# Layer 2's output projection as three rounded products by groups of four heads, one normalisation moved to GpSimd, and layer 3's score halves issued together

### What is the reference?

```python
qh = _split_heads(jnp.einsum('bnq,qi->bni', x, Wq))
kh = _split_heads(jnp.einsum('bmc,ci->bmi', context, Wk))
vh = _split_heads(jnp.einsum('bmc,ci->bmi', context, Wv))
sim = jnp.einsum('hid,hjd->hij', qh, kh) * SCALE
mean = jnp.mean(sim, axis=-1, keepdims=True)
sim = (sim - mean) * ATTN_MATRIX_SCALE + mean
attn = jax.nn.softmax(sim, axis=-1)
out = jnp.einsum('hij,hjd->hid', attn, vh)
...
return jnp.einsum('bni,iq->bnq', out, Wout) + bout
```

### What does the change do?

In layer 2, Wout and the heads' outputs are split into high and low parts too, so that the projection is three rounded products for each head. It is done for four heads at a time (two parts to a chunk, two tiles in each of two steps), and the two parts are added by VectorE. psO is now read by ScalarE (high part) and then by VectorE (low part), where VectorE alone copied it. The first of a unit's four divisions goes from ScalarE to GpSimd. Wout's split is made ahead of the units. In layer 3 the second half of a quad's scores is issued right behind the first, ahead of the side work.

```diff
                 act.wait_ge(q_in, 16)
                 nc.scalar.activation(Wq[0][:, :, :], Wqf[:, :, :], ACT.Copy).then_inc(q_hi, 1)
+                act.wait_ge(o_in, 16)
+                nc.scalar.activation(Wout[0][:, :, :], Wof[:, :, :], ACT.Copy).then_inc(Wo_hi, 1)
...
-OUT_RING = 12
+OUT_RING = 5
+PARTS = 2
+HP = H2 // PARTS
...
-YSTEPS = range(2, 2 + TPC)
+YSTEPS = {2: (0, 1), 3: (2, 3)}
...
-                if what == "s" and part == 1 and u >= H2 and u % H2 in YSTEPS:
-                    order.append(("y", u // H2 - 1, u % H2 - YSTEPS.start))
-    return order + [("y", ALL_CHUNKS - 1, t) for t in range(TPC)]
+                if what == "s" and part == 1 and u >= HP:
+                    order += [("y", u // HP - 1, t) for t in YSTEPS.get(u % HP, ())]
+    return order + [("y", UNITS // HP - 1, t) for t in range(TPC)]
...
+                    def normalise_first(u):
+                        n = score_tile(u, 0)
+                        pool.wait_ge(rinv_done, n + 1)
+                        nc.gpsimd.tensor_scalar(prob[:, u % 2 * TPC, :], prob[:, u % 2 * TPC, :], rinv[:, n % NS:n % NS + 1], None,
+                                                ALU.mult).then_inc(norm0_done, 1)
...
-                        pe.wait_ge(norm_done, score_tile(u + 1, 0))
+                        pe.wait_ge(norm_done, (TPC - 1) * (u + 1))
+                        pe.wait_ge(norm0_done, u + 1)
...
-                    def project_out(c, t):
-                        bank = take("y", c, t)
-                        pe.wait_ge(o_done, (c + 1) * H2)
-                        for h in range(H2):
-                            last = nc.tensor.matmul(bank[:, 0:C], outT[:, (c * H2 + h) % OUT_RING, t * P:(t + 1) * P], Wout[:, h, :],
-                                                    start=(h == 0), stop=(h == H2 - 1))
+                    def project_out(part, t):
+                        bank = take("y", part, t)
+                        pe.wait_ge(o_done, (part + 1) * HP)
+                        for u in range(part * HP, (part + 1) * HP):
+                            last = mm3(nc, bank[:, 0:C], [z[:, u % OUT_RING, t * P:(t + 1) * P] for z in outT],
+                                       [z[:, u % H2, :] for z in Wout], u % HP == 0, u % HP == HP - 1)
...
+                    def out_high(u):
+                        if not 0 <= u < UNITS:
+                            return
+                        act.wait_ge(pv_ps, block(u + 1, 0))
+                        if u >= OUT_RING:
+                            act.wait_ge(y_ps, TPC * ((u - OUT_RING) // HP + 1))
+                        nc.scalar.activation(outT[0][:, u % OUT_RING, :], psO[:, :], ACT.Copy).then_inc(o_hi, 1)
...
                         p_high(s_ - 2, 4)
                         q_high(s_ + 1)
                         next_x_high(s_ - 1)
-                        normalise_p(s_, 0)
                         p_high(s_ - 1, 0)
+                        out_high(s_ - 2)
...
-                        dve.wait_ge(pv_ps, block(u + 1, 0))
-                        if u >= OUT_RING:
-                            dve.wait_ge(y_ps, TPC * ((u - OUT_RING) // H2 + 1))
-                        nc.vector.tensor_copy(outT[:, u % OUT_RING, :], psO[:, :]).then_inc(o_done, 1)
+                        dve.wait_ge(o_hi, u + 1)
+                        nc.vector.tensor_tensor(outT[1][:, u % OUT_RING, :], psO[:, :], outT[0][:, u % OUT_RING, :].bitcast(F32),
+                                                ALU.subtract).then_inc(o_done, 1)
...
             if u + 1 < len(quads):
-                order.append(("s", *quads[u + 1], 0))
+                order += [("s", *quads[u + 1], z) for z in range(2)]
             spent += weight[i] * 0.5
             put = take_until(side, put, spent / sum(weight))
-            if u + 1 < len(quads):
-                order.append(("s", *quads[u + 1], 1))
             order.append(("pv", *quads[u]))
```

More of the change, by code:

```diff
@@ L643, in keys_and_values2 @@
         Wqf = s.sb("Wqf", [P, CT, INNER])
+        Wof = s.sb("Wof", [P, H2, C])
+        o_in, Wo_hi = s.sem("o_in"), s.sem("Wo_hi")
         kf = s.sb("kf", [P, 2, J])
@@ L660, in _ @@
                 sp.dma_start(Wqf[:, :, :], io["Wq2"].rearrange("(k p) d -> p k d", p=P)).then_inc(q_in, 16)
-                sp.dma_start(Wout[:, :, :], io["Wout"].rearrange("(h p) e -> p h e", p=P)).then_inc(w_in, 16)
+                sp.dma_start(Wof[:, :, :], io["Wout"].rearrange("(h p) e -> p h e", p=P)).then_inc(o_in, 16)
                 sp.dma_start(w["bout"][:, :], io["bout"].partition_broadcast(P)).then_inc(w_in, 16)
@@ L664, in _ @@
                 sp.dma_start(w["ident"][:, :], io["ident"]).then_inc(w_in, 16)
-                sp.wait_ge(w_in, 64)
+                sp.wait_ge(w_in, 48)
             @block.gpsimd
@@ L722, in _ @@
                 nc.vector.tensor_tensor(Wq[1][:, :, :], Wqf[:, :, :], Wq[0][:, :, :].bitcast(F32), ALU.subtract)
+                dve.wait_ge(Wo_hi, 1)
+                nc.vector.tensor_tensor(Wout[1][:, :, :], Wof[:, :, :], Wout[0][:, :, :].bitcast(F32), ALU.subtract)
                 for i, (j, rows, n) in enumerate(pieces):
@@ L763, in layer2 @@
                  V=[keep.sb(f"V{i}", [P, JT, INNER], F32R) for i in range(2)],
-                 Wout=keep.sb("Wout", [P, H2, C]), bout=keep.sb("bout", [P, C]), ident=keep.sb("ident", [P, P]),
+                 Wout=[keep.sb(f"Wout{i}", [P, H2, C], F32R) for i in range(2)], bout=keep.sb("bout", [P, C]), ident=keep.sb("ident", [P, P]),
                  nhalf=keep.sb("nhalf", [P, 1]), xs=keep.sb("xs", [P, NT, C]))
@@ L774, in layer2 @@
             pT = [s.sb(f"pT{i}", [P, PT_RING, CHUNK], F32R) for i in range(2)]
-            outT = s.sb("outT", [P, OUT_RING, CHUNK])
+            outT = [s.sb(f"outT{i}", [P, OUT_RING, CHUNK], F32R) for i in range(2)]
             y = xn
-            NS = CHUNKS * H2 * TPC
+            NS = 4 * TPC
             nmax = s.sb("nmax", [P, NS])
@@ L796, in layer2 @@
             y_ps = s.sem("y_ps")
-            pv_ps, o_done = s.sem("pv_ps"), s.sem("o_done")
+            pv_ps, o_hi, o_done, norm0_done = s.sem("pv_ps"), s.sem("o_hi"), s.sem("o_done"), s.sem("norm0_done")
             y_done, st_done, veps_done, rstd_done, ln_done = (
@@ L855, in _ @@
                         residuals(c)
[L856 to L859, removed]
+                    for u in range(UNITS):
+                        normalise_first(u)
+                        if u >= H2 and u % H2 == HP:
+                            roots(u // H2 - 1)
+                        if u >= H2 and u % H2 == HP + 2 and u // H2 + 1 < ALL_CHUNKS:
+                            residuals(u // H2 + 1)
+                    roots(ALL_CHUNKS - 1)
                 @blk.tensor
@@ L1013, in chunk_out @@
                     def chunk_out(u):
-                        if H2 <= u < UNITS and u % H2 in YSTEPS:
-                            residual(u // H2 - 1, u % H2 - YSTEPS.start)
-                        if H2 <= u < UNITS and u % H2 == YSTEPS.stop:
+                        if HP <= u < UNITS:
+                            for t in YSTEPS.get(u % HP, ()):
+                                residual(u // HP - 1, t)
+                        if H2 <= u < UNITS and u % H2 == HP + 1:
                             layer_norm(u // H2 - 1)
@@ L1044, in head_out, with residual @@
                             return
-                        dve.wait_ge(pv_ps, block(u + 1, 0))
-                        if u >= OUT_RING:
-                            dve.wait_ge(y_ps, TPC * ((u - OUT_RING) // H2 + 1))
-                        nc.vector.tensor_copy(outT[:, u % OUT_RING, :], psO[:, :]).then_inc(o_done, 1)
-                    def residual(c, t):
+                        dve.wait_ge(o_hi, u + 1)
+                        nc.vector.tensor_tensor(outT[1][:, u % OUT_RING, :], psO[:, :], outT[0][:, u % OUT_RING, :].bitcast(F32),
+                                                ALU.subtract).then_inc(o_done, 1)
+                    def residual(part, t):
+                        c = part // PARTS
                         n = c * TPC + t
                         i = n % NT
-                        dve.wait_ge(y_ps, n + 1)
+                        dve.wait_ge(y_ps, part * TPC + t + 1)
                         dve.wait_ge(xb_done, TPC * (c + 1))
-                        nc.vector.tensor_tensor(y[:, i, :], ring[at["y", c, t] % RING][:, 0:C], xn[:, i, :], ALU.add).then_inc(y_done, 1)
-                        dve.wait_ge(y_done, n + 1)
+                        if part % PARTS > 0:
+                            dve.wait_ge(y_done, (part - 1) * TPC + t + 1)
+                        nc.vector.tensor_tensor(y[:, i, :], ring[at["y", part, t] % RING][:, 0:C], xn[:, i, :], ALU.add).then_inc(y_done, 1)
+                        if part % PARTS < PARTS - 1:
+                            return
+                        dve.wait_ge(y_done, part * TPC + t + 1)
                         nc.vector.bn_stats(stats[:, i, :], y[:, i, :]).then_inc(st_done, 1)
@@ L1101, in _ @@
```

(2 more changed lines are left out.)

### What did one profiled run look like?

How to read it: one execution, slowest core, us unless ns; L and a number is a source line. 1 busy time by engine, 2 the same in 40 slices (tenths; PEclk the granted TensorE clock), 3 DMA queues, 4 the chain that set the end, 5 groups by cost and what they waited for, 6 DMA issues and landing times. The chain is left out here.

```text
span 2274.1 us, 36337 instructions
## 1 busy us (share of the span) xinstructions
PE 1984.8 (87%) x13220; PEld 1479.6 (65%) x13220; DVE 1424.8 (63%) x3108; ACT 1181.0 (52%) x2121; POOL 349.1 (15%) x450
## 2 busy tenths in 40 slices
PE   8899868999999999999935888888888988739996
PEld 6788737888888888888823444444444443426775
DVE  1577646767677676776634566666666666327776
ACT  0344426868777786777611455555555545412231
POOL 0222200000000000000022012122030020114455
PEclk9899979999999999999966899999989888859998
DMA  4102030000000000000023213122221221040110
GB/s 144 56 22 72 20 113 10 10 1 19 15 6 19 1 20 1 10 10 1 10 82 56 48 29 57 29 66 39 48 48 23 35 35 42 1 136 29 56 38 28
DMA packets 69214, 84.60 MB, mean 37 GB/s; under 512 B 15064, under 2 KB 60208, under 8 KB 68784
## 3 DMA queue, kind: packets, MB, share of 16 engines
q1 hardware_dynamic: 67904, 81.56, 14.6%
q10 hardware_dynamic: 1136, 0.73, 0.1%
HBM read 40.04 MB, written 16.78 MB: 25 GB/s over the span
## 5 line engine op out<-in xcount | busy, mean ns | idle before, releaser
L1784 DVE TENSOR_REDUCE soft_mx<-soft_bank 128x1 f32<-128x512 f32 (+3 forms) x640 | 377.4, 631 | 142.8 <-PE soft_bank L1530 110.6
L1680 ACT ACTIVATE soft_pT<-soft_psS 128x1024 f32<-128x1024 f32 (+3 forms) x384 | 301.4, 811 | 182.7 <-PE soft_psS L1561 139.8
L1032 DVE TENSOR_TENSOR attn_pT<-attn_ring,attn_pT 128x512 fp32r<-128x512 f32 (+1 forms) x320 | 218.5, 683 | 134.2 <-ACT attn_pT L962 134.0
L962 ACT ACTIVATE attn_pT<-attn_ring 128x512 fp32r<-128x512 f32 (+1 forms) x320 | 193.8, 606 | 135.9 <-PE attn_ring L910 68.9
L1520 PE MATMUL soft_bank<-keep_ks,soft_qs 48*128 48x512 f32 (+3 forms) x768 | 162.5, 443 | 101.6 <-DVE soft_mx L1784 79.5
L1010 DVE TENSOR_REDUCE attn_nmax<-attn_psS 128x1 f32<-128x616 f32 x256 | 203.5, 795 | 53.8 <-PE attn_psS L83 51.9
L1520 PEld LDWEIGHTS soft_bank<-keep_ks,soft_qs 48*128 48x128 f32 x768 | 75.8, 198 | 213.7 <-DVE soft_mx L1784 147.2
L952 ACT ACTIVATE attn_prob<-attn_prob,attn_rinv 128x616 f32<-128x616 f32 x256 | 203.6, 830 | 0.0
L943 ACT ACTIVATE attn_prob<-attn_psS,attn_nmax 128x616 f32<-128x616 f32 x256 | 199.9, 785 | 3.9 <-DVE attn_nmax L1010 3.4
L910 PE MATMUL attn_ring<-keep_ident,attn_prob 128*128 128x128 f32 (+1 forms) x1280 | 191.2, 272 | 1.0 <-DVE attn_pT L1032 0.6
L1575 PE MATMUL soft_psO<-soft_pT,keep_V 128*32 128x512 f32 (+3 forms) x1536 | 183.6, 553 | 2.3 <-ACT soft_pT L1680 2.3
(11 more groups left out here) (298 smaller groups left out, 4248.8 us busy)
## 6 DMA issues: line engine op xcount, KB each, us to landing
soft_qs<-soft_qk SPq DMA_DIRECT2D x192, 64.0 KB, 2.3
keep_ks<-soft_qk SPq DMA_DIRECT2D x192, 64.0 KB, 2.4
x_layer<-attn_xn SPq DMA_DIRECT2D x12, 512.0 KB, 2.9
keep_xs<-x_layer SPq DMA_DIRECT2D x5, 1024.0 KB, 5.6
fold_x_all<-in_x SPq DMA_DIRECT2D x4, 1024.0 KB, 13.0
keep_xT<-in_xT SPq DMA_DIRECT2D x4, 1024.0 KB, 6.5
x_attended<-keep_xs SPq DMA_DIRECT2D x8, 512.0 KB, 3.2
keep_x<-x_attended SPq DMA_DIRECT2D x4, 1024.0 KB, 5.6
```

The lines of the kernel that those rows point to most:

```text
L962: nc.scalar.activation(pT[0][0:rows, g % PT_RING, :], ring[at["p", u, j] % RING][0:rows, :], ACT.Copy).then_inc(p_hi, 1)
L1032: nc.vector.tensor_tensor(pT[1][0:rows, g % PT_RING, :], ring[at["p", u, j] % RING][0:rows, :], pT[0][0:rows, g % PT_RING, :].bitcast(F32) ...
L1680: nc.scalar.activation(pT[:, (2 * u + z) % 4, :, 0:wd], psS[z][:, :, 0:wd], ACT.Exp, scale=SCALE3).then_inc(exp_done, 1)
L1784: nc.vector.tensor_reduce(heads, bank[at[name] % RING3][:, 0:len(zs) * wd].rearrange("p (z w) -> p z w", w=wd), X, ALU.max).then_inc(dve_r ...
```

### How fast was the old version?

| | before |
|---|---|
| median of 3 runs | 2266.65 us (2265.77 to 2270.15) |
| the profiled execution | 2275.92 us, span 2274.1 us |
| mean granted TensorE clock | 0.926 |
| busy over the span: PE, DVE, ACT, POOL | 87%, 63%, 52%, 15% |
| output projection of layer 2 (L926), TensorE busy | 115.3 us |
| 512-column rounded products of layer 2 by the timeline, start to start | 0.23 us (699.77, 700.00) |
| 308-column rounded products, start to start | 0.14 us (702.47, 702.61) |
| TensorE busy in 1320 to 1500 us (layer 3) | 156.62 of 180 us, clock 0.94 |

### What was expected?

Layer 2 was taken to be bound by TensorE, so its waits count in full: 2267 - 26 + 105 + 45 + 3 - 8 = 2386 us, and with a little for a lower clock 2390 us, range 2315 to 2435.

### Faster or slower?

Change in run time: +8.6%.

The changed kernel takes 2464.76 us (median of 4 runs, 2449.9 to 2467.21) against 2266.48 us for the kernel before, run beside it. The ratio is 1.0858, 95% interval 1.0813 to 1.0902: 198 us slower, where 123 us slower was forecast.

A forecast was written before the change was run, and what follows sets the result against it.

The forecast's parts named there:

- What bounds layer 2: Layer 2, 560 to 800 us: TensorE is always busy at full clock, so its work and any wait it gets count in full.
- The wait in every step: Layer 2, each unit: ScalarE stands still until psO is complete, so TensorE waits about 1.7 us, about 105 us in 63 units.
- The query projection's wait: Layer 2, behind two projection tiles: the query projection waits 1.5 us for p4's bank in 31 steps, about 45 us.
- the wait of the second tile: Layer 2, where two projection tiles sit together: no wait was counted for the second; only the query projection behind them got one.
- The saving of the rounded products: Layer 2's projection: a tile goes from 3.61 us to about 2.8 us, 26 us less over 32 tiles.
- Wout's split: Splitting Wout into high and low parts costs 3 us.
- Layer 3: Layer 3 may gain 8 us from earlier exponentials.
- The division on GpSimd: Layer 2: the division that leaves ScalarE frees time that ScalarE doesn't lack; no saving was counted.
- A lower clock: Where TensorE waits: a little added for a lower clock, taking the sum from 2386 to 2390 us.

### Why was the prediction right in direction and too small?

**Main cause, shown.** Layer 2 was bound by TensorE, which was busy in all of 470 to 1110 us. It runs in steps, one for each of its 64 units (a chunk of 512 tokens and one head), and in a step the probabilities pass through a ring of three banks as five transposed blocks, p0 to p4, each read by ScalarE (high part) and then by VectorE (low part) before its bank is free. The change put ScalarE's copy of the head's output (the bank psO) into ScalarE's fixed order at a place that it reaches 2.36 us before that bank is complete. ScalarE works through its list in order, so the exponential behind the copy started late, TensorE waited 1.10 us for it and 0.29 us for a ring bank, and a step without projection tiles grew from 10.48 to 12.04 us. With nothing but that copy moved behind the next three ScalarE tasks, these steps went back to 10.49 us and the kernel from 2464.8 to 2345.2 us. The second cause is where the projection tiles stand: two together, ahead of the first product with the values. In half of the steps the second tile waited 1.54 us and the query projection 1.47 us for banks of the three-bank ring. With the tiles behind that product and nothing else moved, the kernel took 2386.7 us. With both moves it took 2271.0 us, no different from the kernel before (ratio 0.9991, 0.996 to 1.0023); in its trace layer 2 is still 12.4 us longer than before (922.4 against 910.0 us from its first row maximum to layer 3's first exponential), and a shorter layer 3 makes up for that.

**What bounds layer 2: right.** The prediction took every wait of TensorE as lost in full. The stretch that had no pause before has 111.5 us of pauses in 640 after.

**The wait in every step: right in cause, near in size.** It was forecast that ScalarE would stand still for psO, and that TensorE would wait 1.7 us for it in each of 63 steps, 105 us; steps without tiles grew by 1.56 us, 98 us over 63. One detail was off: the wait was forecast at p4's transposes, for the bank of p1, and 1.10 us of it came one operation earlier, at the scores that need the bank which the late exponential empties. The late copy holds up both, and the forecast followed only the bank of p1.

**The query projection's wait: right in cause.** Two tiles together make the query projection behind them take p4's bank, and for that a wait of 1.5 us in 31 steps was forecast; 1.47 us were recorded in each step with tiles, of which there are 30.

**The step that failed: the sum counted one wait at the tiles where there are two.** The prediction had the query projection wait for p4's bank, and it put the wait of the second tile ahead of it at nothing, without a reason. The ring has three banks, so of two tiles in a row the first takes p2's bank, the second p3's and the query projection p4's. P3's bank is free when VectorE has made the low part of p3, and in VectorE's order that stands behind a reciprocal which waits for the next unit's first exponential: the second tile waited 1.54 us for it. And a wait costs more than its record. By starts, the second tile began 1.70 us later than it would have without a break (693.88 against 692.06 and 0.12), and its first product then took 0.11 us longer than the others to the next start (694.11), so 1.81 us for a recorded 1.54; the query projection in the same way 1.75 for 1.47. Over 30 steps the second tile's wait makes 54 us and the longer query wait 8 us: 62 of the 75 us by which the forecast fell short.

**The saving of the rounded products: too large.** Forecast were 26 us over 32 tiles, from a tile of 3.61 us and one of 2.8. The 3.61 us were the length of a merged row of 16 matmuls; by starts that tile took 3.27 us (696.09 to the next product at 699.36). The rounded products start 0.118 us apart (ten spacings from 690.88 to 692.06), so the two times twelve products of a whole tile take 2.83 us. That makes 0.44 us less a tile, 14 us in all, and the other 12 us of the shortfall. The terms that are left nearly cancel: the wait in every step came out 7 us smaller and layer 3 gained 4 us more, the 4 us for a lower clock did not come, the first tile of two begins 0.18 us late by starts, which no term had (5 us), and the medians lie 198 us apart where the profiled executions lie 191.

The smaller saving is also part of why mending both waits gave no faster kernel. With both moves a step with two half tiles (a projection tile over four of the eight heads each) takes 3.7 us more than a step without (14.18 against 10.48), where in the kernel before a step with one whole plain tile took 3.45 us more (13.93 against 10.48): the two half tiles are 2.83 us of it, and the second one still waits 0.59 us.

**Wout's split: right. Layer 3: the right way, its size open.** From the last low part of K to layer 2's first scores it is 29.8 us before (325.6 to 355.4) and 33.3 after (323.2 to 356.5): 3.5 us, forecast 3. Layer 3 took 12.4 us less than before (694.1 against 706.5), forecast 8. The three other kernels with its new order took 686.2 to 692.9 us there, and another with the old order 699.5 us. That is one profile each, and the two with the old order differ by 7 us, so the sign is likely and the size is open; no run changed layer 3's order alone.

**The division on GpSimd: right.** It was called of no use, since ScalarE had time to spare. Alone in the kernel before it left layer 2 at 886.5 us, against 886.3 us, and the kernel at 2269.45 us (ratio 0.995).

**A lower clock: wrong, and small.** 4 us were added for a lower clock where TensorE waits; the granted clock stayed at 1.00 in 470 to 1110 us through all the waits.

The Trainium skill, "Perfetto Trace Analysis", section "Optimization Strategy", tells the reader to look for the same gap repeating on the engine that should be saturated, and names too few buffers as a possible reason. This trace agrees as far as the tiles' waits of 1.54 and 1.47 us are for banks of the ring; no run here added a bank. The gap that repeats in every step was not one of buffers: moving one copy in ScalarE's order took a step without tiles back to 10.49 us, with the same three banks and the same single psO.

### What carries over to other kernels?

When an operation is added to an engine that has time to spare, ask not how long it takes but what it waits for, and what stands behind it in that engine's order: 0.6 us of copy cost 1.56 us in each step, since it was reached 2.36 us too early, and nothing in such a step when it came three tasks later. When several results share a ring in a row, write down for each of them which earlier bank it takes and when that one is drained; it is the second and third of the row that wait, and each wait must be in the sum. Read durations of pipelined matmuls from start to start, not from a merged row, before a saving is made of their difference.

### What was not expected of the hardware?

- A multiplication of 128x616 float32 by a column takes 1.83 us on GpSimd, 0.83 us on ScalarE, and a scale and add of the same shape 0.54 us on VectorE (L714). The Trainium skill, "GPSIMD Engine Reference", section "Engine selection", calls an operation of one input "roughly line-rate" there; here it took 3.4 times as long as on VectorE, and the measurement decides.
- Pauses of 1.1 to 1.5 us, one in a step without tiles and three in a step with two, left the granted clock at 1.00 in 470 to 1110 us, with TensorE busy for 528 of 640 us.
- After a wait, the first of TensorE's products of 256 columns took 0.22 or 0.23 us to the next start (690.66 to 690.88, 693.88 to 694.11), where they otherwise start 0.12 us apart. So the wait cost 0.1 us more than its record shows. Another 0.16 us came on top, since the recorded wait of 1.54 us begins only at the end of the row before it, and a stream without a break would have started the next product earlier than that.
